# A two-layer feature-interaction network: the order of gathers and low halves, and x1's rows four partitions apart

**Trace summary.** The page is one execution under the profiler, slowest core; times in us unless marked ns, Lnnn a source line. Parts: engine busy times, 40 slices in busy tenths (PEclk is TensorE's granted clock), DMA queues, the critical chain, the costliest instruction groups (busy, mean ns, idle before and its releaser), DMA issues.

```text
span 2144.9 us, 27325 instructions
## 1 busy us (share of the span) xinstructions
PE 2050.4 (96%) x6876; PEld 1292.8 (60%) x6876; DVE 2018.9 (94%) x915; ACT 1696.9 (79%) x5006; POOL 1535.9 (72%) x833
## 2 busy tenths in 40 slices
PE   4999999999999999999999999999999999999998
PEld 1566666666666666666656666666656666666654
DVE  3999999999999999999999999999999999999991
ACT  2788888888888888888888888888878888878882
POOL 5777877777877777877867877877767877877430
PEclk9999999999999999999999999999999999999999
DMA  7878878778878778878888878778878888888850
GB/s 203 209 197 220 208 195 214 202 192 223 204 205 209 207 200 211 205 205 208 205 195 216 209 200 210 207 195 217 211 197 207 207 195 216 213 202 205 206 125 0
DMA packets 124048, 426.66 MB, mean 199 GB/s; under 512 B 25553, under 2 KB 25937, under 8 KB 115714
## 3 DMA queue, kind: packets, MB, share of 16 engines
q1 hardware_dynamic: 92562, 322.24, 55.0%
q0 software_dynamic: 31472, 104.25, 24.0%
HBM read 195.97 MB, written 12.60 MB: 97 GB/s over the span
## 4 chain that ended last, share of the span: by engine, by line
PE 58%; POOL 25%; issue 8%; DMA 3%; ACT 3%; DVE 2%; SPq 1%; POOLq 0%; ACTq 0%; DVEq 0%
PE ps L687 47%; POOL z_low L336 13%; PE ps L665 9%; POOL gathered L302 8%; POOL zs L328 2%; POOL gates L316 1%; ACT ps L556 1%; DVE z L492 1%; DMA field_rows<-gathered 1%; DMA gathered<-in_table,row_no 1%; ACT z_high L591 1%; PE ps L776 1%; DVE z_low L453 1%; SPq L227 0%; POOL row_no L296 0%
## 5 line engine op out<-in xcount | busy, mean ns | idle before, releaser
L591 ACT ACTIVATE z_high<-z 128x2048 fp32r<-128x2048 f32 x320 | 606.9, 1912 | 132.0 <-DVE z L492 130.2
L302 POOL DMA_INDIRECT gathered<-in_table,row_no x256 | 610.9, 2386 | 65.1 <-issue 51.2
L336 POOL TENSOR_TENSOR z_low<-z,z_high 128x2048 fp32r<-128x2048 f32 x128 | 591.6, 4622 | 85.3 <-ACT z_high L591 57.8
L556 ACT ACTIVATE ps<-ps,b_sb 128x64 f32<-128x64 f32 x2048 | 598.6, 321 | 9.1 <-PE ps L687 9.0
L492 DVE TENSOR_TENSOR z<-x_arr,rot 128x2048 f32<-128x2048 f32 x256 | 580.2, 2287 | 14.6 <-DMA x_arr<-x 12.5
L492 DVE TENSOR_TENSOR z<-x_arr,rot_ps 128x2048 f32<-128x2048 f32 x256 | 573.2, 2280 | 12.2 <-ACT rot_ps L605 12.2
L687 PE MATMUL ps<-z_high,w_high 128*128 128x512 f32 x1280 | 486.1, 461 | 55.4 <-POOL z_low L336 55.4
L556 ACT ACTIVATION_READ_ACCUMULATOR ps<-ps,b_sb 128x1 f32 x2048 | 495.9, 242 | 0.0
L453 DVE TENSOR_TENSOR z_low<-z,z_high 128x2048 fp32r<-128x2048 f32 x192 | 464.3, 2418 | 27.9 <-ACT z_high L591 27.7
L665 PE MATMUL ps<-z,w_sb 128*128 128x512 f32 x1024 | 461.8, 594 | 6.2 <-ACT ps L556 4.4
L687 PE MATMUL ps<-z,w_sb 128*128 128x512 f32 x1024 | 460.3, 592 | 1.0 <-DVE z L492 1.0
(11 more groups left out here) (54 smaller groups left out, 1242.1 us busy)
## 6 DMA issues: line engine op xcount, KB each, us to landing
rot<-field_rows SPq DMA_DIRECT2D x256, 512.0 KB, 6.1
x_arr<-x SPq DMA_DIRECT2D x128, 512.0 KB, 8.3
x_arr<-x SPq DMA_DIRECT2D x256, 256.0 KB, 5.8
zs<-z POOLq DMA_DIRECT2D x64, 1024.0 KB, 10.9
fields<-field_rows SPq DMA_DIRECT2D x63, 512.0 KB, 6.2
leftover<-field_rows SPq DMA_DIRECT2D x64, 256.0 KB, 3.8
z_parts<-leftover POOLq DMA_DIRECT2D x63, 256.0 KB, 3.7
field_rows<-gathered POOLq DMA_DIRECT2D x62, 128.0 KB, 4.6
```

The costliest lines, as they stand in the source:

```text
L302: pool.indirect_dma_start(gathered[:, j * D:(j + 1) * D], None, table, bass.IndirectOffsetOnAxis(ap=row_no[:, part, n:n + 1], axis=0)).the ...
L336: pool.tensor_tensor(z2_low[:, LOW_SLOT[p], :, :], z[:, SLOT2[p], :, :], z2_high[:, HIGH_SLOT[p], :, :].bitcast(F32), op=ALU.subtract).the ...
L556: last = act.activation(ps[rows, half, at:at + D], ps[rows, half, at:at + D], ACT.Relu, bias=bias[rows, :], accum_out=sums[rows, e:e + 1])
L591: act.activation(z2_high[:, HIGH_SLOT[p], :, :], z[:, SLOT2[p], :, :], ACT.Copy).then_inc(high_ready, 1)
```

**Starting point.**

| what | us |
|---|---|
| median of 3 runs | 2149.12 |
| the profiled execution / its span | 2146.65 / 2144.9 |
| TensorE busy | 2050.4 (96%) |
| VectorE busy | 2018.9 (94%) |
| ScalarE busy | 1696.9 (79%) |
| GpSimd busy | 1535.9 (72%) |
| granted TensorE clock, mean | 0.998 |

**Task.**

```python
e = jnp.stack([tbl_0[ids[:, 0]], ..., tbl_31[ids[:, 31]]], axis=1)   # 1024 x 32 x 64
def _cin_layer(h, h0, W, b):
    Wr = W.reshape(W.shape[0], h.shape[1], h0.shape[1])
    x = jnp.einsum('bhd,bmd,ohm->bod', h, h0, Wr) + b[None, :, None]
    return jax.nn.relu(x)
x1 = _cin_layer(e, e, W1, b1)                 # 128 rows
direct2 = _cin_layer(x1[:, :64], e, W2, b2)   # 128 rows
z = jnp.sum(jnp.concatenate([x1[:, 64:], direct2], axis=1), axis=-1)
h = jnp.concatenate([z, dense_ctx], axis=1)
h = jnp.maximum(h @ W_top1 + b_top1, 0.0)
h = jnp.maximum(h @ W_top2 + b_top2, 0.0)
y = h @ W_top3
```

**Patch.** Three things are changed. In GpSimd's order no gather stands any more between the adding DMA and the first low half of a phase; the gathers displaced from there follow the low halves, one of the second part moves into the even phase, and the two parts of a group count their landings on semaphores of their own. The 128 rows of x1 are permuted by the order of W1's rows, so that the 32 rows of a half that are spread lie four partitions apart instead of side by side; the kept sums are then copied in one operation instead of two, the dense inputs are loaded late onto rows of their own, and W_top1's rows follow. VectorE computes the last pair's low half (pair 7 of the chunk before) ahead of the summed pair's product instead of after it.

```diff
--- before.py
+++ after.py
@@ -144,9 +144,9 @@
         w1_here, w2_here, dense_here, top_here = sem("w1_here"), sem("w2_here"), sem("dense_here"), sem("top_here")
         w1_ready, w5h_ready, w5_ready = sem("w1_ready"), sem("w5h_ready"), sem("w5_ready")
         w2h_ready, w2m_ready, w2_ready = sem("w2h_ready"), sem("w2m_ready"), sem("w2_ready")
-        feat_zero, ids_summed = sem("feat_zero"), sem("ids_summed")
+        ids_summed = sem("ids_summed")
         row_ready = sem("row_ready")
-        rows_here = sem("rows_here")
+        rows_here = [sem(f"rows_here{part}") for part in range(2)]
         stored0, stored = sem("stored0"), sem("stored")
         fields_here, apart_here = sem("fields_here"), sem("apart_here")
         rot_here = [[sem(f"rot_here{s}_{j}") for j in range(2)] for s in range(2)]
@@ -182,8 +182,8 @@
 
         def repeated(u, first, count):
 
-            at = 64 * u + first
-            return x1[at:at + count, :].unsqueeze(1).to_broadcast([count, REPS, N])
+            at = 4 * first + u
+            return x1[at:at + 4 * count - 3:4, :].unsqueeze(1).to_broadcast([count, REPS, N])
 
 
         @block.sync
@@ -198,8 +198,6 @@
             sp.dma_start(b2_sb[:], b2).then_inc(w1_here, 16)
             sp.dma_start(w2_all, w2).then_inc(w2_here, 16)
 
-            sp.wait_ge(feat_zero, 1)
-            sp.dma_start(feat_b[0:DENSE, :], dense).then_inc(dense_here, 16)
             for dst, src in ((wt3_sb, wt3), (bt1_sb, bt1), (bt2_sb, bt2)):
                 sp.dma_start(dst[:], src).then_inc(dense_here, 16)
 
@@ -228,7 +226,8 @@
                                          repeated(u, 16 * (1 - r), 16)).then_inc(x1_arr_here[s][1], 16)
 
 
-            sp.wait_ge(rows_here, 16 * JG)
+            for part in range(2):
+                sp.wait_ge(rows_here[part], 8 * JG)
             for qp in range(2):
                 for again in range(2):
                     store(sp, 0, qp, again, stored0)
@@ -277,6 +276,9 @@
             sp.wait_ge(z2_ready, PAIRS2 * (CH - 1))
             for dst, src in ((wt1a_sb, wt1a), (wt1b_sb, wt1b), (wt2_sb, wt2)):
                 sp.dma_start(dst, src).then_inc(top_here, 16)
+
+            sp.wait_ge(kept1, CH)
+            sp.dma_start(feat_b[0:4 * DENSE:4, :], dense).then_inc(dense_here, 16)
             sp.wait_ge(y_ready, 2)
             sp.dma_start(y, y_sb).then_inc(y_stored, 16)
             sp.wait_ge(y_stored, 16)
@@ -284,7 +286,6 @@
 
         @block.gpsimd
         def _(pool):
-            pool.memset(feat_b[:], 0.0).then_inc(feat_zero, 1)
             pool.wait_ge(ids_here, 32)
 
             pool.tensor_tensor(ids_sb[:], ids_sb[:], base_sb, op=ALU.add).then_inc(ids_summed, 1)
@@ -301,11 +302,12 @@
                     j = part * (JG // 2) + n
                     pool.indirect_dma_start(gathered[:, j * D:(j + 1) * D], None, table,
                                             bass.IndirectOffsetOnAxis(ap=row_no[:, part, n:n + 1], axis=0)
-                                            ).then_inc(rows_here, 16)
+                                            ).then_inc(rows_here[part], 16)
 
             def store_group(g):
 
-                pool.wait_ge(rows_here, 16 * JG * (g + 1))
+                for part in range(2):
+                    pool.wait_ge(rows_here[part], 8 * JG * (g + 1))
                 for qp in range(2):
                     for again in range(2):
                         store(pool, g, qp, again, stored)
@@ -341,7 +343,8 @@
             pool.wait_ge(row_ready, 2)
             gathers(0)
             gathers(1)
-            pool.wait_ge(rows_here, 16 * JG)
+            for part in range(2):
+                pool.wait_ge(rows_here[part], 8 * JG)
             row_numbers(1, 0)
             row_numbers(1, 1)
             pool.wait_ge(row_ready, 4)
@@ -351,23 +354,24 @@
             store_group(1)
             row_numbers(2, 0)
             def group(i):
+
                 add_leftover(i, 1)
                 pool.wait_ge(stored, 16 * STORES * (i + 1))
                 pool.wait_ge(row_ready, 2 * i + 5)
                 row_numbers(i + 2, 1)
                 gathers(0, 0, 2)
                 add_products(i, 0)
+                low(i, 0, 3)
                 gathers(0, 2, 3)
-                low(i, 0, 3)
+                pool.wait_ge(row_ready, 2 * i + 6)
+                low(i, 0, 5)
                 gathers(0, 3, 4)
-                low(i, 0, 5)
+                gathers(1, 0, 1)
                 add_leftover(i, 2)
-                pool.wait_ge(rows_here, 16 * (JG * (i + 2) + JG // 2))
-                pool.wait_ge(row_ready, 2 * i + 6)
+                pool.wait_ge(rows_here[0], 8 * JG * (i + 3))
                 row_numbers(i + 3, 0)
-                gathers(1, 0, 2)
+                gathers(1, 1, 3)
                 add_products(i, 1)
-                gathers(1, 2, 3)
                 low(i, 1, 3)
                 gathers(1, 3, 4)
                 low(i, 1, 5)
@@ -496,9 +500,9 @@
                 if not last:
                     products1(i, k + 1, 0)
                     products16(i, k + 1)
-                products2(i, k, 0, last)
                 if exists(i, k, 1):
                     low(i, k - 1, 7)
+                products2(i, k, 0, last)
                 products2(i, k, 1, last)
                 products2(i, k, 2, last)
                 if not last:
@@ -562,17 +566,14 @@
 
                 act.wait_ge(x1_ready, 2 * i + k + 1)
                 if exists(i, k, 1):
-                    act.wait_ge(kept1, 2 * (2 * i + k))
+                    act.wait_ge(kept1, 2 * i + k)
                 relu_sums(ps1, b1_sb, sums1, slice(0, P), 0, EX // 2)
 
             def sum1_end(i, k):
 
                 relu_sums(ps1, b1_sb, sums1, slice(0, P), EX // 2, EX).then_inc(sum1_done, 1)
                 act.wait_ge(sum1_done, 2 * i + k + 1)
-                for first in (32, 96):
-                    rows = slice(first, first + 32)
-                    act.activation(feat_b[rows, bass.ds((2 * i + k) * EX, EX)], sums1[rows, :],
-                                   ACT.Copy).then_inc(kept1, 1)
+                act.activation(feat_b[:, bass.ds((2 * i + k) * EX, EX)], sums1[:], ACT.Copy).then_inc(kept1, 1)
 
             def sum2(i, k):
 
@@ -625,7 +626,7 @@
 
             high16(0, 0)
             relu1(0, 0)
-            act.wait_ge(dense_here, 64)
+            act.wait_ge(dense_here, 48)
             sum1_begin(0, 0)
             sum1_end(0, 0)
             phase(0, 0)
@@ -761,7 +762,7 @@
             pe.wait_ge(dense_here, 64)
             for half in range(2):
                 cols = slice(half * HALF, (half + 1) * HALF)
-                pe.wait_ge(kept1, 2 * CH)
+                pe.wait_ge(kept1, CH)
                 pe.wait_ge(kept2, CH - 1 if half == 0 else CH)
                 for m in range(4):
                     if half:
@@ -799,7 +800,7 @@
     out["dense"] = np.ascontiguousarray(
         a["dense_ctx"].reshape(2, 2, GROUPS, JG, DENSE).transpose(4, 2, 0, 1, 3).reshape(DENSE, B))
 
-    rows1 = np.r_[0:32, 64:96, 32:64, 96:128]
+    rows1 = np.arange(O).reshape(4, F0).T.reshape(O)
     w1 = a["L0_rec_W1"][rows1].reshape(O, F0, F0)
     t, i, k = np.ix_(np.arange(4), np.arange(F0), np.arange(REPS))
     one, other = i + 0 * t + 0 * k, (i + 4 * t + k) % F0
@@ -821,8 +822,10 @@
     out["b1"], out["b2"] = a["L0_rec_b1"][rows1].reshape(P, 1), a["L0_rec_b2"].reshape(P, 1)
     wt1 = a["W_top1"]
     out["wt1a"] = np.ascontiguousarray(wt1[HID:HID + O])
-    gap = np.zeros((32, TOP1), np.float32)
-    out["wt1b"] = np.concatenate([wt1[HID + O:], gap[DENSE:], wt1[0:32], gap, wt1[32:HID]])
+    out["wt1b"] = np.zeros((O, TOP1), np.float32)
+    out["wt1b"][0:4 * DENSE:4] = wt1[HID + O:]
+    for v in range(2):
+        out["wt1b"][2 + v::4] = wt1[F0 * v:F0 * (v + 1)]
     out["bt1"] = np.ascontiguousarray(a["b_top1"].reshape(4, P).T)
     out["wt2"] = np.ascontiguousarray(a["W_top2"].reshape(4, P, TOP2).transpose(1, 0, 2))
     out["bt2"] = np.ascontiguousarray(a["b_top2"].reshape(2, P).T)
```

**Outcome.** The edit saved 1.3% of the run time.

The changed kernel takes 2118.53 us (2117.68 to 2122.57, four runs), against 2147.35 us for the kernel before in the same session: a ratio of 0.987, 95% interval 0.9852 to 0.9888. The profiled executions span 2120.9 us after and 2144.9 before; the profiled execution of the changed kernel is the slowest of its four.

A forecast was written before the change was run, and what follows sets the result against it. TensorE was taken as nearly full in the steady part, losing mostly the wait for GpSimd's first low half. 2149 less 22 (gather) less 10 (VectorE product) gave about 2117 us, range 2096 to 2142.

The forecast's parts named there:

- main mechanism: Steady part: TensorE loses mostly the wait for GpSimd's first low half, 55.4 us in 64 waits, the most the change can return.
- The wider spread of x1's rows, put at nothing: x1's rows in the changed kernel: their wider spread was counted as bringing no gain, 0 us.
- The high half lets only 0.7 of the gather's 2.65 us through, 22 us in 31 pairs: Even phase: without the gather the low half begins at 1029.4 instead of 1030.10, limited by ScalarE's high half; 22 us gained.
- A quarter of 1.3 us a pair, 10 us, from the VectorE product that ran into GpSimd's second low half: VectorE's product took 3.58 us, its sister 2.29; an earlier second low half returns a quarter of the difference, 10 us.
- The fourth gather lands so late that the odd phase waits for it: Odd phase's row numbers, gathers, gate and low half wait; 1 us each pair gives about 2180 us; slower has chance 0.12.
- The earlier last low half on VectorE may eat part of the gain: VectorE's order: it delays the summed product, hence ScalarE's negated copy, and may cost some gain; counted as nothing.

**Why the prediction held, and where its reasons did not.**

The forecast was 2117 us, 2096 to 2142; measured were 2118.5. Its main mechanism was right: TensorE lost time mostly in waiting for GpSimd's first low half of a phase, this low half was late mainly in the even phase (the phase of a group's first chunk), and ScalarE's high half, from which it is computed, sets how far it can move. Its account of which part of the change does this was half of the story, and that the number came within 2 us is in part luck.

**The main cause.** In the even phase the first low half was 0.7 us late, and the change took this lateness away: TensorE's wait for the first low halves fell from 55.4 to 30.7 us, by 24.7 us, and the span of the profiled execution by 24.0. The lateness in the even phase took two things together, a gate that came late and a gather behind it (the gate is the small DMA that holds back the adding DMA until TensorE has used the negated copy), and either part of the change alone is enough to end it. GpSimd's queue in an even phase of the kernel before:

```profile
1018.59 1.81 POOL L296 COPY row_no<-ids_sb 128x4 int32 x1 [1.73 <-DMA field_rows<-gathered]
1020.56 2.94 POOL L302 DMA_INDIRECT gathered<-in_table,row_no  x1 [0.16 <-issue]
1023.80 1.81 POOL L302 DMA_INDIRECT gathered<-in_table,row_no  x1 [0.30 <-PE ps L687]
1025.61 0.55 POOL L316 DMA_DIRECT2D gates<-ids_sb  x1
1026.14 1.01 POOL L328 DMA_DIRECT2D zs<-z  x1
```

and ScalarE's high half for the same pair of tiles, from its timeline, in this even phase and in the odd phase behind it:

```profile
1027.41 1.91 ACT L591 ACTIVATE z_high<-z 128x2048 fp32r<-128x2048 f32 x1
...
1059.81 1.91 ACT L591 ACTIVATE z_high<-z 128x2048 fp32r<-128x2048 f32 x1
```

The row numbers waited 1.73 us for the stores of the group before, so two gathers still filled the queue ahead of the gate, and the gate came at their end, 1025.61, with no idle time before it. The adding DMA's issue ended at 1027.15. The next gather then held the queue from 1027.46 to 1030.11. The high half was there at 1029.32; the low half began at 1030.10, 0.78 us later, where the odd phase's began 0.09 us after its high half (1061.72 to 1061.81). Without that gather the queue is free at 1027.15, before the high half. In the odd phase the gate stood at 1056.61, 5.11 us ahead of the end of the high half; with as early a gate the even phase's would come 1.4 us sooner, and the queue would be free at about 1028.7 even with the gather, before the high half again (an estimate from these rows).

The runs bear this out. With the new gather order alone the gate was still late, the low half was in time, and the kernel took 2123.1 us instead of 2149.2. With x1's rows four partitions apart alone, the gather stayed where it was, the even phase's gate was on time, the low half too, and the kernel took 2124.3 us. Both together, with VectorE's order as before, took 2116.1 us against 2151.7, where multiplied ratios of the two would give 2099. Over 28 steady pairs of phases it was 1798.8 us before, 1774.2 with the gathers alone, 1779.0 with the rows alone and 1775.9 with both: each removes the same wait.

The odd phase was not quite free of it. In four of the 28 pairs of the kernel before its gate came late too, after 8.16 us of idle time in which GpSimd waited for nothing that the profile shows, and the low half began as the gather ended:

```profile
408.30 0.55 POOL L316 DMA_DIRECT2D gates<-ids_sb  x1 [8.16 <-issue]
...
417.39 2.64 POOL L302 DMA_INDIRECT gathered<-in_table,row_no  x1 [0.30 <-issue]
419.99 4.69 POOL L336 TENSOR_TENSOR z_low<-z,z_high 128x2048 fp32r<-128x2048 f32 x1
```

The new gather order ends this as well; the wider rows alone leave it, which is most of the 4.8 us between their two steady stretches.

**The wider spread of x1's rows, put at nothing.** Taken alone, this step failed, and the prediction gave no reason for it: the spread as the only change, with what comes along with it, made the kernel 25 us faster. VectorE hardly waits for x1's arrangement (12.5 us in three waits before), but others use the DMA engines. On top of the new gather order it does add nothing to the steady pairs (1774.2 us without, 1775.9 with it), so the sum was not hurt. The DMA queues of the kernel before (queue, kind: packets, MB, share of 16 engines' time), and GpSimd's stores in its list of DMA issues (times each, KB, median us to landing):

```profile
q1 hardware_dynamic: 92562, 322.24, 55.0%
...
field_rows<-gathered POOLq DMA_DIRECT2D x62, 128.0 KB, 4.6
```

and with the wider rows alone:

```profile
q1 hardware_dynamic: 92562, 322.24, 48.4%
...
field_rows<-gathered POOLq DMA_DIRECT2D x62, 128.0 KB, 2.4
```

The same packets and bytes take a smaller share of the engines' time, and GpSimd's stores land after 2.4 us instead of 4.6. The wait of the row numbers for these stores, 67.9 us in all before, is no longer in the list. With only what came along with the wider rows (no clearing, late dense inputs, one copy of the sums) it was 68.6 us and the kernel took 2147.7 us, 4 us less, so the spread itself did it. The page "SBUF — State Buffer" of the Trainium skill, section "Door 1: The DMA port swizzle", says that DMA bandwidth goes by how many SBUF ports the partitions reach, and that 32 neighbouring partitions reach half as many ports as all 128; a transfer's 32 rows, four partitions apart, reach both halves. The fall from 55.0 to 48.4% agrees, but no run here shows a port.

**The high half lets only 0.7 of the gather's 2.65 us through, 22 us in 31 pairs.** Right. The usual steady pair of phases, the median, shrank by 0.66 us, from 64.10 to 63.44. The mean shrank by 0.81 us, from 64.24 to 63.44 (28 pairs: 1798.79 to 1776.24 us), since seven pairs had run longer, the four above among them. Letting GpSimd's queue reach the first low half still sooner can bring nothing now: in the changed kernel GpSimd waits for the high half each time, 241 us in all.

**A quarter of 1.3 us a pair, 10 us, from the VectorE product that ran into GpSimd's second low half.** This term was too large, and nothing of it is seen in the time. That product fell only from 3.58 to 3.09 us in the even phase, against 2.28 us for its sister, since it starts at 1026.81 while the second low half still runs to 1027.75. The lateness that was taken away covers the usual pair's 0.66 us, and the seven longer pairs the rest of the mean's 0.81, so no time is left for this term. The Trainium skill, page "SBUF — State Buffer", under "Reading the diagram", says that a VectorE operation with two SBUF inputs and a GpSimd operation that reads SBUF block each other; the trace agrees: 0.94 us of overlap made the product 0.81 us longer, while products that read one factor from PSUM run beside the low halves at their usual length (two of them took 4.48 us from 1014.83 on, beside the low half that began at 1015.26).

Other things that were not forecast stand in its place. The longer pairs gave about 4 us. The first low half of all came at 63.62 us instead of 66.75 in the profiled executions, 3 us at the start. This goes with the wider rows: in the three profiled kernels that have them it came at 59.17 to 64.29 us, in the five without at 66.75 to 67.90, so its size varies by some us from one execution to the next.

**The fourth gather lands so late that the odd phase waits for it.** This was the way to a slower result, and it is real. With only the even phase's gathers moved behind the low halves the kernel took 2140.3 us, 9 us less, against 26 with the whole new order of gathers: the odd phase's row numbers waited 3.01 us for the late gather, its gate came late, and the gather that still stood behind that gate made its low half late. The change as a whole escapes since no gather stands behind the odd phase's gate either.

**The earlier last low half on VectorE may eat part of the gain.** Alone it made the kernel 5 us slower by the medians (ratio 1.0014, 1.0002 to 1.0026), and undone in the changed kernel it gave 2116.1 us; the steady stretch was the same within 0.3 us. Its cost is seen at the end: the last first low half came 29.9 us after the one before it in the changed kernel and 30.2 with this order alone, and 27.86 to 28.05 in the six profiled kernels with the old order, so about 2 us once. TensorE's matmuls show no wait for that low half before, so there was nothing to win.

**What stays open.** Why wider rows take less of the DMA engines' time was not taken apart, nor how that makes the stores land sooner. One way is that they no longer meet the spread: before, the queue that issues the spread was held by it until 1011.42 us and the stores were issued from 1011.11; with the wider rows alone it was held until 995.76 and the stores came at 1000.32. No run separates this from the rest. The 8.16 us of idle time of every twelfth phase have no cause in the profile. Nor was it tried to bring the high half forward, the wait that is left (30.7 us of TensorE).

**What to carry to other kernels.**

When an operation is late at the end of an in-order queue, write down the queue's entries and the time at which its other input is there: what counts is by how much the queue comes after that input, here 0.7 us, not how long the entry in front is (2.65 us). Here either of two cures took almost the whole gain of the steady part, the two didn't add up, and a cure that only pushed an entry down the queue made the next operation late. Look at more than one pair of phases: one pair showed the odd phase in time, and every sixth was not. A transfer that hardly any engine waits for may still be worth spreading over more partitions, because another queue's transfers may land sooner, as the stores here: look at the share of engine time of a DMA queue at equal bytes.

**What was not expected of the hardware.**

Spreading the source rows of an SBUF-to-SBUF DMA four partitions apart, with the same packets and bytes, lowered its queue's share of the DMA engines' time from 55.0 to 48.4%. The four transfers of 256 KB of one phase held their issuing queue for 8.9 us on average before and for 5.6 in the changed kernel (100 to 2000 us of SyncE's timelines; 5.7 with the wider rows alone), in the stretch shown here 9.32, before:

```profile
1002.10 9.32 SPq L227 DMA_DIRECT2D x_arr<-x  x4
```

and in the changed kernel:

```profile
1019.25 5.66 SPq L225 DMA_DIRECT2D x_arr<-x  x4
```

The landing didn't improve throughout: the transfers of 512 KB fell from 8.3 to 6.3 us with the wider rows alone, those of 256 KB rose from 5.8 to 7.2, and the 512 KB transfers from field_rows to fields, which were not changed, from 6.2 to 10.3.
